# Small matmuls with an unread output ahead of four of TensorE's waits in an attention loop

**Trace summary.** How to read it: one execution, slowest core, us unless ns; L and a number is a source line. 1 busy time by engine, 2 the same in 40 slices (tenths; PEclk the granted TensorE clock), 3 DMA queues, 4 the chain that set the end, 5 groups by cost and what they waited for, 6 DMA issues and landing times. The chain is left out here.

```text
span 826.2 us, 22391 instructions
## 1 busy us (share of the span) xinstructions
PE 597.6 (72%) x7048; PEld 480.0 (58%) x7049; DVE 492.8 (60%) x1367; ACT 342.7 (41%) x734; POOL 422.3 (51%) x531
## 2 busy tenths in 40 slices
PE   6345776667776767865674410699999999999991
PEld 4233555455555555653453310598989899888771
DVE  1145777778767778675774313266666666665752
ACT  1023443444344444344432110465555555555550
POOL 4023355666555766545644320126666566666653
PEclk9767776788876788776877655799999999999996
DMA  5224333233333333332321107403332233223311
GB/s 198 72 58 110 91 95 106 80 108 96 87 107 78 108 108 94 83 105 71 103 68 34 34 17 208 155 15 53 53 52 45 46 50 45 34 40 48 46 22 20
DMA packets 76990, 62.84 MB, mean 76 GB/s; under 512 B 38805, under 2 KB 72038, under 8 KB 76550
## 3 DMA queue, kind: packets, MB, share of 16 engines
q1 hardware_dynamic: 50502, 41.29, 17.7%
q0 software_dynamic: 14224, 11.95, 9.2%
q10 hardware_dynamic: 12208, 8.88, 3.8%
HBM read 36.28 MB, written 17.54 MB: 65 GB/s over the span
## 5 line engine op out<-in xcount | busy, mean ns | idle before, releaser
L396 POOL DMA_INDIRECT slots<-XR,slotu x64 | 76.0, 1187 | 88.5 <-DVE slotu L683 69.3
L1097 PE MATMUL HP<-xh,W1H 128*128 128x256 f16 (+1 forms) x464 | 119.6, 260 | 1.7 <-issue 0.9
L1098 PE MATMUL HP<-xl,W1H 128*128 128x256 f16 (+1 forms) x464 | 118.5, 257 | 0.0
L1099 PE MATMUL HP<-xh,W1L 128*128 128x256 f16 (+1 forms) x464 | 118.5, 257 | 0.0
L1112 PE MATMUL OP<-W2H,hh 128*128 x392 | 106.8, 273 | 0.1
L1114 PE MATMUL OP<-W2H,hl 128*128 x392 | 106.8, 273 | 0.0
L1113 PE MATMUL OP<-W2L,hh 128*128 x392 | 106.8, 273 | 0.0
L1156 ACT ACTIVATE hf<-HP,b1s 128x256 f32<-128x256 f32 (+1 forms) x232 | 88.2, 431 | 23.0 <-PE HP L1099 22.3
L1337 POOL TENSOR_TENSOR xb<-X,b2s 128x512 f32<-128x512 f32 (+1 forms) x29 | 30.1, 1039 | 123.8 <-DVE r L1267 97.2
L1259 DVE TENSOR_TENSOR hl<-hf,hh 128x512 f16<-128x512 f32 (+1 forms) x116 | 72.0, 629 | 28.3 <-ACT hh L1166 28.2
L1349 POOL DMA_INDIRECT out<-y,du x49 | 81.6, 1665 | 13.9 <-issue 11.6
(11 more groups left out here) (195 smaller groups left out, 1536.3 us busy)
## 6 DMA issues: line engine op xcount, KB each, us to landing
stg<-in_w SPq DMA_DIRECT2D x32, 512.0 KB
X<-slots SPq DMA_DIRECT2D x20, 258.0 KB, 3.1
QA<-qkh SPq DMA_DIRECT2D x64, 41.2 KB, 2.1
KA<-qkh ACTq DMA_DIRECT2D x64, 41.2 KB, 2.2
out<-HR SPq DMA_DIRECT2D x16, 128.0 KB
W2L<-in_patch_t SPq DMA_DIRECT2D x6, 288.0 KB, 9.0
H<-in_txt SPq DMA_DIRECT2D x16, 91.0 KB
HR<-in_txt SPq DMA_DIRECT2D x16, 91.0 KB
```

What stands on the lines that cost most here:

```text
L396: nc.gpsimd.indirect_dma_start(out=a["slots"], out_offset=bass.IndirectOffsetOnAxis(ap=slotu[0:n, half, c:c + 1], axis=0), in_=XR[0:n, hal ...
L1097: mm(out, wh, xh[:, par, k, 0:n], start=(k == 0), stop=False)
L1098: mm(out, wh, xl[:, par, k, 0:n], start=False, stop=False)
L1099: ins = mm(out, wl, xh[:, par, k, 0:n], start=False, stop=(k == KD - 1))
```

**Starting point.**

- time, median of 3: 825.2 us
- the profiled execution: its own time, its span: 827.94 us, 826.2 us
- mean granted clock of TensorE: 0.822
- busy over the span: TensorE, VectorE, GpSimd, ScalarE: 597.6, 492.8, 422.3, 342.7 us
- granted clock in ten stretches of 40 us from 40 to 440 us (the loop): 0.66, 0.74, 0.74, 0.79, 0.74, 0.82, 0.75, 0.76, 0.77, 0.74
- TensorE busy in the stretch 240 to 280 us: 27.49 of 40 us
- VectorE busy in the same stretch: 31.39 of 40 us
- granted clock from 600 to 700 us (experts): 1.00

**Reference program.**

```python
h = tok(x, W, b, cls_token)                 # 16 x (1 + 36) x 256
h = concatenate([h, txt], axis=1)           # 16 x 165 x 256
h = h + attn(layernorm(h), W_qkv, W_o)      # 16 heads of 16, rotary, causal softmax
h = h + moe(layernorm(h), router_w, w1, b1, w2, b2, gamma, beta)   # top 2 of 8 experts
```

**Patch.** A helper `keep_busy(n)` issues n matmuls of a 128x128 identity in bf16 with itself, into columns 384 to 511 of a PSUM bank of which the kernel reads only columns 0 to 329. Nothing reads what they write. Eight stand ahead of the third quarter of the turned scores, 16 ahead of the last quarter of the scores, ten ahead of the turning of the second norm's output and ten ahead of the logits: 44 in a full turn of the loop.

```diff
@@ -741,6 +741,11 @@
                 mm(out, xh_, wl_, start=False, stop=False)
                 return mm(out, xl_, wh_, start=False, stop=stop)
 
+            def keep_busy(n):
+
+                for _ in range(n):
+                    mm(AQ[:, 1, 512 - P:512], ident_b[:, :], ident_b[:, :], start=True, stop=True, skip_group_check=True)
+
             def turn(dst, src, done):
                 for k in range(KD):
                     for half in range(2):
@@ -916,16 +921,20 @@
                 if there(b - 1):
                     scores(b - 1, 1 - par, 2)
                 if there(b - 2):
+                    keep_busy(8)
                     scores_turned(b - 2, par, 2)
                 if there(b - 1):
+                    keep_busy(16)
                     scores(b - 1, 1 - par, 3)
                 if there(b - 2):
                     scores_turned(b - 2, par, 3)
                 if there(b - 3):
+                    keep_busy(10)
                     x2_turn(b - 3)
                 if there(b - 1):
                     maxima_turn(b - 1)
                 if there(b - 3):
+                    keep_busy(10)
                     logits(b - 3)
                 if there(b - 2):
                     sums(b - 2)
```

**Estimate beforehand.** TensorE's in-order bursts and waits, slowed by the low clock, were taken to sit on the loop's chain, VectorE limiting next. 40% of some 40 us, 16 us, less 1 us for overruns, gave 810 us, range 793 to 823.

**After the run.** New time over old: 0.9952, so close to no change.

The changed kernel takes 821.75 us (median of 20 runs, 816.91 to 826.75) against 825.35 us for the kernel before (20 runs, 823.84 to 829.56). The ratio is 0.9952, 95% interval 0.9934 to 0.997: faster by half a per cent, 3.6 us where about 15 were forecast. Medians are over all runs of a kernel; ratios are against the kernel before in the same round (medians of 825.35 to 827.99 us) and leave out slow runs, those more than 1.5% above the fastest of their kernel.

The account below looks back on a forecast made before the run.

Parts of the forecast that it names:

- the 1 us that was set aside for dummies that overrun: Attention loop: 1 us taken off the 16 us gain for dummy matmuls that outlast the wait they fill.
- the dummies cost next to nothing where they stand: 44 added matmuls a batch, 2.4 to 4.7 us, ahead of waits that ended later anyway, some 5 us a batch.
- the slow clock behind the waits: Transposes of XR, logits and sums behind TensorE's waits run at half speed, clock 0.50, the 1.2 GHz level.
- 2.7 us a batch, some 40 us: Saving if the clock stayed at 2.4 GHz: logits, sums and transposes of XR together, over sixteen batches.
- The 0.9 us of the logits: Saving a batch claimed for the logits, 26.3 us over 14 batches, if the clock stayed at 2.4 GHz.
- the sums' 1.2 us: Saving a batch claimed for the sums, 34.0 us over 14 batches, if the clock stayed at 2.4 GHz.
- The transposes' 0.55 us: Saving a batch claimed for the transposes of XR, at 295 ns instead of 434 ns.
- All of that stands ahead: The 2.7 us a batch precede VectorE's reciprocal, normalising and next x_low, so were claimed to sit on the loop's chain.
- I count 40% of it: Share of the 40 us counted, 16 us, as VectorE becomes the limit and the clock still falls in some batches.
- VectorE takes over as the limit: In the loop's fast stretch VectorE was busy 11.81 of 13.50 us, so it was to become the next limit.
- The strongest way to the other side: Clock falls all the same; dummies at 107 ns outlast two 1.0 us waits by 0.1 to 0.3 us a batch: 828 us.

**Why the prediction was wrong.**

The direction was right (ratio 0.9952, interval 0.9934 to 0.997), and 821.75 us lies within the range of 793 to 823, but the gain is 3.6 us where 15 were forecast. The main cause is that the prediction's price for a held clock was much too high. It added up 2.7 us a turn, some 40 us in all, and counted 40% of that. With dummies in every wait of the loop, 114 a turn, the clock was held at 0.99 and the kernel gained 15 us in all (ratio 0.9819), about 1.2 us in a typical turn. Forty per cent of 15 us, less the 1 us that was set aside for dummies that overrun, is 5 us; the measured interval stands for 2.5 to 5.4 us.

The second cause: the dummies in these four waits hold the clock in only part of the turns, and in some of these they merely move its fall into the projection to Q and K, which is dense and lies on the loop's chain. In the profiled run of the changed kernel the logits ran at the high level in 5 of 11 turns in mid-loop, and in two of those five the projection's matmuls averaged 303 and 321 ns instead of 235. Two neighbouring turns took 23.8 and 25.5 us, the second with such a projection, where the kernel before took 24.5 and 25.0. With the same four places and longer dummies, 90 a turn, nearly all turns had fast logits and the mean clock in mid-loop was 0.91 instead of 0.78, but the time was that of before (ratio 0.9995), because the projection's matmuls ran at 343 ns in the median; with 24 dummies more a turn ahead of the projection, the clock was 0.99 and the ratio 0.9819.

Point by point:

- That the dummies cost next to nothing where they stand was right. With 114 of them a turn the kernel was 1.8% faster, and in a turn of the changed kernel with a low clock the logits came 15.3 us after its opening, as before.
- That the slow clock behind the waits was worth removing was right, but its price, "2.7 us a batch, some 40 us", was the step that failed most: it was 15 us with the clock held all through. The instructions did get faster by about what was counted; what failed is that all of it should reach the loop's chain. The 0.9 us of the logits count: VectorE's choice of experts came 16.4 instead of 17.3 us after a turn's opening. Of the sums' 1.2 us only 0.3 counts, for the reciprocal waits for VectorE's choice of experts, which takes 2.4 us; delaying the sums by 0.9 us in a kernel with the clock held left the reciprocal where it was. The transposes' 0.55 us does not count, for ScalarE's copy behind them starts only when its own four DMA issues are over; with the copy ahead of the issues the kernel took 815.25 us against 827.99 without a single dummy. "All of that stands ahead" of VectorE's next operations was true of the order and false of the chain: beside the sums and beside the transposes another engine's work ended later.
- "I count 40% of it" came near the share of turns, 5 of 11, though it had no count behind it. But such a share supposes that the low clock, where it stays, costs what it cost before. In the kernel before, the low stretches lay mostly where TensorE waited or was not the last to finish; the change made them shorter (3.5 us in places, before about 10) and in part moved them. In a turn with the projection at 1.2 GHz VectorE's residual came at 9.4 instead of 7.2 us after the opening, and the choice of experts at 18.1, 0.8 us later than before although the logits ran fast. The prediction had no term for that.
- That VectorE takes over as the limit was right in part: with the clock held it works without a wait from the choice of experts to the next turn's opening, but ahead of the choice it still waits 1.0 us for the logits, and the turn does not get shorter than 23.3 us until these come earlier.
- The strongest way to the other side, dummies that outlast their waits, did not happen. The other way to lose, a fall of the clock in dense work, the prediction did not see.

One thing is not settled: which turn of the changed kernel holds the clock. Its 20 runs spread over 9.8 us (816.91 to 826.75), those of the kernel before over 5.7. That the spread comes from where the falls land is argued, not shown: five runs with dummies in all waits and ScalarE's copy first also spread over 9.5 us, and with the maxima turned first as well over 1.7.

**What to carry to other kernels.**

Matmuls' own times at the two clocks do not add up to what a held clock is worth: here they gave 40 us, and filling every wait once measured 15. A higher mean clock is no gain in itself: find which stretch is low, whether TensorE's end is the last to arrive there, and what stands next if the fall moves; dummies in some of a loop's waits can push the fall into its dense part, and then more of them gain nothing until the wait ahead of the dense part is filled too. Before crediting an engine's saving, look at what else its reader does last; here a DMA issue queue on ScalarE and a short chain on VectorE hid more than half of it, and swapping two calls gave over three times what the dummies gave. Matmuls that only fill waits also lengthen the loop's code, and that has an edge, here between 114 and 130 a turn.

**What the runs showed of the hardware.**

- At 114 dummies a turn the loop ran freely; at 130 TensorE stopped for about 4 us at each jump back, 84 instruction transfers instead of 38, and the kernel took 856.32 us. Where between the two the edge lies was not tried.
- In the kernel before, the granted clock fell to 0.50 at 251.9 us, inside a wait of 1.97 us for VectorE's maxima with one of 0.92 us shortly ahead of it, and it was back at 1.00 from 265.5 us, after TensorE had been busy throughout from 258.7 us on. The Trainium skill's page "TensorE: Matmul & The Clock Gate" says in its section "What's actually happening" that the low level is the default and activity releases it; the trace agrees in that the clock came back during dense work. The clock can also fall in dense work: in the changed kernel it fell in the middle of the projection, behind waits of 1.87 and 0.91 us (0.23 us matmuls became 0.34 us from 315.4 us on).
- ScalarE's four DMA issues took 2.5 us of its time in a turn, and the idle time behind them was put down to TensorE in the profile.
